# Routed feed-forward stage: the expert choice before the low-rank input, and the shared expert's output products between the last down products

## The edit

VectorE does the choice of the experts and their weights first and the split low-rank input xs after it (xs was first). TensorE turns the probabilities after the first half of the shrink products, turns the weights ahead of item 1 instead of after it, and makes no filling products before the first use of ws. ScalarE copies the turned weights ahead of the second relu, and VectorE makes ws right after item 0's h. At the end the shared expert's output products of tiles 1 and 3 stand behind the down product of expert 14, those of tiles 0 and 2 behind that of expert 15, and no longer in front of each tile's grow products; of the six filling products behind the last down product five are left.

```diff
@@ -1331,6 +1331,9 @@
                 act.activation(x_hi[:, :], xl_bank[:, :], ACT.Copy).then_inc(s_xhi, 1)
 
                 for n in range(ITEMS2 + 2):
+                    if n == 1:
+                        act.wait_ge(s_wTf, 1)
+                        act.activation(wT_hi[:, :], misc[0:2 * E2, :], ACT.Copy).then_inc(s_wThi, 1)
                     if n < ITEMS2:
                         if not dve_relu(n):
                             act.wait_ge(s_g, n + 1)
@@ -1341,9 +1344,6 @@
                         if n >= 2:
                             act.wait_ge(s_qu, n - 1)
                         act.activation(q[:, n % 2, :], r[:, n % 2, :], ACT.Square).then_inc(s_q, 1)
-                    if n == 1:
-                        act.wait_ge(s_wTf, 1)
-                        act.activation(wT_hi[:, :], misc[0:2 * E2, :], ACT.Copy).then_inc(s_wThi, 1)
                     if n >= 2:
                         m = n - 2
                         act.wait_ge(s_h, m + 1)
@@ -1373,10 +1373,6 @@
                 def step(ins):
                     tally(ins, s_step)
                     tally.settle(s_step)
-
-                dve.wait_ge(s_xhi, 1)
-                dve.scalar_tensor_tensor(xs[:, :], x_hi[:, :], keep_x[:, 0:1], xl_bank[:, :], ALU.mult, ALU.add)\
-                   .then_inc(s_xs, 1)
 
                 def choose():
 
@@ -1407,6 +1403,9 @@
 
                 choose()
                 weigh()
+                dve.wait_ge(s_xhi, 1)
+                dve.scalar_tensor_tensor(xs[:, :], x_hi[:, :], keep_x[:, 0:1], xl_bank[:, :], ALU.mult, ALU.add)\
+                   .then_inc(s_xs, 1)
                 for n in range(ITEMS2):
                     dve.wait_ge(s_u, n + 1)
                     dve.wait_ge(s_q, n + 1)
@@ -1416,13 +1415,12 @@
                         dve.tensor_tensor(h[:, 0, :], q[:, 0, :], u_bank[0][:, :], ALU.mult).then_inc(s_h, 1)
                         dve.wait_ge(s_h, 1)
                         dve.engine_nop().then_inc(s_qu, 1)
+                        dve.wait_ge(s_wThi, 1)
+                        dve.wait_ge(s_const, 1)
+                        dve.scalar_tensor_tensor(ws[0:2 * E2, :], wT_hi[:, :], keep_w[:, 0:1], misc[0:2 * E2, :],
+                                                 ALU.mult, ALU.add).then_inc(s_ws, 1)
                     else:
                         dve.tensor_tensor(qu[:, n % 2, :], q[:, n % 2, :], u_bank[n % 2][:, :], ALU.mult).then_inc(s_qu, 1)
-                        if n == 1:
-                            dve.wait_ge(s_wThi, 1)
-                            dve.wait_ge(s_const, 1)
-                            dve.scalar_tensor_tensor(ws[0:2 * E2, :], wT_hi[:, :], keep_w[:, 0:1], misc[0:2 * E2, :],
-                                                     ALU.mult, ALU.add).then_inc(s_ws, 1)
                         if dve_relu(n + 1) and n + 1 < ITEMS2:
                             dve.wait_ge(s_g, n + 2)
                             dve.tensor_scalar(r[:, (n + 1) % 2, :], g_bank[(n + 1) % 2][:, :], 0.0, None, ALU.max)\
@@ -1467,13 +1465,12 @@
                 for k in range(KH):
                     ins = both(misc[0:E2, :], "router", E2, k, prep.hi[:, k, :], prep.lo[:, k, :], k == 0, k == KH - 1)
                 ins.then_inc(s_lg, 1)
-                for k in range(KH):
-                    ins = both(xl_bank[:, :], "shrink", P, k, prep.hi[:, k, :], prep.lo[:, k, :], k == 0, k == KH - 1)
-                ins.then_inc(s_xl, 1)
+                both(xl_bank[:, :], "shrink", P, 0, prep.hi[:, 0, :], prep.lo[:, 0, :], True, False)
                 pe.wait_ge(s_prT, 1)
                 for t in range(NT):
                     ins = pe.transpose(misc[:, t * E2:(t + 1) * E2], probT[:, t * P:(t + 1) * P], ident[0:E2, 0:E2])
                 ins.then_inc(s_pt, 1)
+                both(xl_bank[:, :], "shrink", P, 1, prep.hi[:, 1, :], prep.lo[:, 1, :], False, True).then_inc(s_xl, 1)
 
                 def weights_turned():
                     pe.wait_ge(s_wt, 1)
@@ -1482,10 +1479,17 @@
                         ins = pe.transpose(misc[0:2 * E2, t * P:(t + 1) * P], twice, ident[:, :])
                     ins.then_inc(s_wTf, 1)
 
+                def shared_down(t):
+                    wait_low(pe, "shared_down", 0, HID)
+                    tok = slice(t * P, (t + 1) * P)
+                    three_pass(pe, v_bank[t][:, 0:HID], s_hi[:, tok], s_lo[:, tok],
+                               wcol(w_hi, "shared_down", 0, HID), wcol(w_lo, "shared_down", 0, HID), True, False)
+
                 for n in range(ITEMS2 + LAG):
                     if n < ITEMS2:
                         gb, ub = g_bank[n % 2], u_bank[n % 2]
                         if n == 1:
+                            weights_turned()
                             pe.wait_ge(s_xs, 1)
                         if n:
                             wait_low(pe, "routed", n - 1, 2 * HID2)
@@ -1502,12 +1506,8 @@
                                 pe.matmul(bk[:, :], wcol(w_hi, "routed", 2 * (n - 1) + which), xs[:, :], start=True, stop=False)
                                 ins = pe.matmul(bk[:, :], wcol(w_lo, "routed", 2 * (n - 1) + which), xs[:, :], start=False, stop=True)
                             ins.then_inc(full, 1)
-                        if n == 1:
-                            weights_turned()
-
                     if 2 <= n <= ITEMS2:
                         if n == 2:
-                            keep_clock(pe, acc_bank[:, :], w_hi[:, 0:512], 4)
                             pe.wait_ge(s_ws, 1)
                         if n > 3:
                             pe.wait_ge(s_h, n - 2)
@@ -1525,14 +1525,22 @@
                                   skip_group_check=True)
                         pe.matmul(acc_bank[:, :], dn, h_lo[:, m % RING, :], start=False, stop=(m == E2),
                                   skip_group_check=True).then_inc(s_d, 1)
-                keep_clock(pe, misc[:, :], w_hi[:, 0:512], 6)
+                        if m == E2 - 2:
+                            pe.wait_ge(*relu_done(ITEMS2 - 2))
+                            shared_down(1)
+                            pe.wait_ge(s_qu, ITEMS2 - 1)
+                            shared_down(3)
+                        if m == E2 - 1:
+                            pe.wait_ge(*relu_done(ITEMS2 - 1))
+                            shared_down(0)
+                            pe.wait_ge(s_qu, ITEMS2)
+                            shared_down(2)
+                keep_clock(pe, misc[:, :], w_hi[:, 0:512], 5)
                 pe.wait_ge(s_alo, 1)
                 wait_low(pe, "grow", 0, HID)
                 for t in range(NT):
                     out = v_bank[t][:, 0:HID]
                     tok = slice(t * P, (t + 1) * P)
-                    three_pass(pe, out, s_hi[:, tok], s_lo[:, tok],
-                               wcol(w_hi, "shared_down", 0, HID), wcol(w_lo, "shared_down", 0, HID), True, False)
                     ins = three_pass(pe, out, a_hi[:, tok], a_lo[:, tok], wcol(w_hi, "grow", 0, HID),
                                      wcol(w_lo, "grow", 0, HID), False, True)
                     ins.then_inc(s_v, 1)
```

## The computation

```python
x2 = x.reshape(-1, d)
shared = x2 @ sw1.T * _sqrelu(x2 @ swg.T) @ sw2.T
xl = x2 @ Wdown.T
probas = jax.nn.sigmoid(x2 @ Wg.T)
_, idx = jax.lax.top_k(probas + biases, K)
p = jnp.take_along_axis(probas, idx, axis=-1)
p = p / p.sum(-1, keepdims=True) * SCALE
w_dense = jnp.zeros((T, E), x2.dtype).at[jnp.arange(T)[:, None], idx].add(p)
acc = jnp.zeros_like(xl)
for e in range(E):
    ye = xl @ rw1[e].T * _sqrelu(xl @ rwg[e].T) @ rw2[e].T
    acc = acc + w_dense[:, e:e + 1] * ye
out = shared + acc @ Wup.T
```

## The kernel as it stood

| | before |
|---|---|
| time, median of 3 | 268.7 us |
| the profiled execution's own time | 268.58 us |
| span of its slowest core (core 3) | 266.9 us |
| spans of all cores | 264.8 to 266.9 us |
| TensorE busy (share of the span) | 232.8 us (87%) |
| VectorE busy | 169.1 us (63%) |
| ScalarE busy | 157.0 us (59%) |
| GpSimd busy | 135.1 us (51%) |
| granted TensorE clock, 119 to 120 us, core 3 | 0.50 |
| granted TensorE clock, 119 to 120 us, cores 0, 1, 2, 5 | 1.00 |

### Its profile

How to read it: one execution, slowest core, us unless ns; L and a number is a source line. 1 busy time by engine, 2 the same in 40 slices (tenths; PEclk the granted TensorE clock), 3 DMA queues, 4 the chain that set the end, 5 groups by cost and what they waited for, 6 DMA issues and landing times. The chain is left out here.

```text
span 266.9 us, 4390 instructions; the slowest of 8 cores (264.8 to 266.9 us)
## 1 busy us (share of the span) xinstructions
PE 232.8 (87%) x1535; PEld 192.2 (72%) x1535; DVE 169.1 (63%) x360; ACT 157.0 (59%) x307; POOL 135.1 (51%) x172
## 2 busy tenths in 40 slices
PE   7793999989659999679899799988999889999971
PEld 7682887788547566548659545466999789999971
DVE  3782135986856999976547524365437967776764
ACT  6548367243745678683535898846596275567421
POOL 5041922536601976575692264483772545785302
PEclk9999599999999999988999999999999999999998
DMA  6994000000000000000079920000003456350001
GB/s 172 355 321 164 1 2 2 0 0 2 0 2 2 0 1 0 0 1 2 0 206 295 336 111 4 0 2 2 0 2 109 147 218 227 74 174 2 1 0 39
DMA packets 3333, 19.88 MB, mean 74 GB/s; under 512 B 1008, under 2 KB 1264, under 8 KB 2032
## 3 DMA queue, kind: packets, MB, share of 16 engines
q1 hardware_dynamic: 3312, 19.61, 22.3%
HBM read 19.34 MB, written 0.26 MB: 73 GB/s over the span
## 5 line engine op out<-in xcount | busy, mean ns | idle before, releaser
L86 PE MATMUL ffn_bank<-ffn_xT_hi,all_w_lo 128*128 128x256 f32 (+2 forms) x136 | 39.3, 289 | 0.0
L320 POOL TENSOR_TENSOR all_w_lo<-all_w,third_w_hi 128x512 fp32r<-128x512 f32 x16 | 22.3, 1425 | 14.9 <-ACT third_w_hi L316 14.9
L320 POOL TENSOR_TENSOR all_w_lo<-all_w,ffn_w_hi 128x512 fp32r<-128x512 f32 x16 | 22.1, 1413 | 14.5 <-ACT ffn_w_hi L316 14.5
L437 ACT ACTIVATE ffn_h_hi<-ffn_h 128x512 fp32r<-128x512 f32 x16 | 10.1, 632 | 28.2 <-DVE ffn_h L519 28.2
L86 PEld LDWEIGHTS ffn_bank<-ffn_xT_hi,all_w_lo 128*128 128x128 f32 (+1 forms) x136 | 25.4, 187 | 0.6
L1299 POOL TENSOR_TENSOR ffn_h_lo<-ffn_h,ffn_h_hi 128x512 fp32r<-128x512 f32 x14 | 18.9, 1353 | 8.0 <-ACT ffn_h_hi L1353 7.9
L84 PE MATMUL ffn_bank<-ffn_xT_hi,ffn_w_hi 128*128 128x256 f32 x64 | 18.3, 287 | 2.0 <-DVE ffn_h L519 2.0
L891 POOL TENSOR_TENSOR attn_at<-attn_at,attn_tri 128x256 f32<-128x256 f32 (+1 forms) x12 | 10.9, 917 | 17.8 <-ACT attn_at L951 17.8
L84 PE MATMUL ffn_bank<-ffn_xT_hi,third_w_hi 128*128 128x256 f32 x64 | 18.3, 286 | 1.1 <-DVE ffn_xT_lo L250 0.7
L522 DVE TENSOR_TENSOR ffn_h_lo<-ffn_h,ffn_h_hi 128x512 fp32r<-128x512 f32 x16 | 11.7, 734 | 11.2 <-ACT ffn_h_hi L437 11.2
L85 PE MATMUL ffn_bank<-ffn_xT_lo,third_w_hi 128*128 128x256 f32 x64 | 18.1, 283 | 0.0
(11 more groups left out here) (376 smaller groups left out, 768.0 us busy)
## 6 DMA issues: line engine op xcount, KB each, us to landing
all_w<-w SPq DMA_DIRECT2D x8, 1536.0 KB, 8.8
all_w<-w SPq DMA_DIRECT2D x1, 3216.0 KB, 18.5
attn_staged<-w SPq DMA_DIRECT2D x3, 512.0 KB, 8.5
all_w<-w SPq DMA_DIRECT2D x1, 1024.0 KB, 20.1
all_x<-x SPq DMA_DIRECT2D x2, 256.0 KB, 3.5
attn_staged<-w SPq DMA_DIRECT2D x1, 280.0 KB, 6.4
out<-all_x SPq DMA_DIRECT2D x2, 128.0 KB, 1.7
all_carry<-carry SPq DMA_DIRECT2D x1, 0.5 KB, 9.6
```

The source lines that it names most:

```text
L86: return pe.matmul(out, w_lo, x_hi, start=False, stop=stop, skip_group_check=True)
L320: return eng.tensor_tensor(self.lo[:, at, cols], self.staged[:, at, cols], self.hi[e % len(self.hi)][:, cols], ALU.subtract)
```

## Forecast, written ahead of the run

VectorE was taken to set the pace between the routed stage's start and end; start, end and tail summed to -0.35 + 1.1 - 0.4 = +0.35 us. Forecast 269.1 us, 267.8 to 270.3 us in 8 of 10.

## Timing with the edit

Change in run time: +0.64%.

The changed kernel takes 270.8 us (median of five runs, 270.3 to 274.11) against 268.7 us before; the ratio is 1.0064, with a 95% interval of 1.0035 to 1.0092. Timed again later, together with the experiments, it took 269.99 us against 268.69 us: 1.0036, interval 1.0012 to 1.006. It is slower by 0.4 to 0.6%. In some runs some cores have a lowered clock for a long stretch and the whole run is longer; the ratios leave these runs out.

The account below looks back on a forecast made before the run.

Parts of the forecast that it names:

- The end costs 1.1 us and gives back 0.4 us: Stage's end: six shared products ahead of each of the last two down products delay the accumulator 1.1 us; tail regains 0.4.
- The start gains 0.35 us: Start of routed stage: choice about 1.5 us earlier, second relu delayed 0.35 us by ScalarE's copy; loop gains about 0.35 us.
- Neither case gets the upper hand: Slowest core, stage's end: clock falls to 0.50 again, about 270.2 us, or is spared, about 268.2 us; neither favoured.
- the 270.2 us written: Time if the slowest core's clock falls again at the stage's end, twelve products costing about 2 us rather than 1.1.

## Looking back

### Why the prediction missed the time

- **The main cause.** Twelve products of the shared expert's output stand ahead of the last two down products, whose operands are nearly ready, and delay the accumulator that everything behind waits for: the wait from the last low part (the remainder of the last item's result) to the accumulator's high part goes from 0.82 to 2.03 us on cores at full clock and from 1.65 and 1.77 us to 3.56 us on cores whose clock is down there. With only the reordered start the kernel took 268.73 us, that of before 268.69 us; with the end as well 269.99 us, and 269.81 us with five more filling products in the tail (the stage's end, up to the next stage's transposes), which left no fall of the clock there. With the same twelve products behind the last down product and the five more filling products it took 268.52 us against 268.84 us. Moved without the filling it stayed at 269.93 us, by another loss: the stage was 0.5 us shorter than before on cores at full clock, but the clock fell in the tail and stood at 0.81 in most of the last stage on four cores.
- **"The end costs 1.1 us and gives back 0.4 us"** (the delay by the twelve products, and what the tail saves without them) was right in mechanism and size: 1.21 us and 0.35 us, at full clock.
- **"The start gains 0.35 us"** was mis-sized: 0.17 us (14.11 to 13.94 us from the first transposes to the third item's square-times-up). The second relu came 0.5 us later, counted from the first transposes, and not 0.35 us, and not for the reason given: it was not ScalarE's copy of the turned weights that held it but the gate product that it reads, which itself ended 0.5 us later (10.5 against 10.0 us from the first transposes), as TensorE turns the weights ahead of it. So the stage grew by 0.70 us at full clock (55.15 to 55.85 us) where 0.35 us was summed.
- **"Neither case gets the upper hand"**, TensorE's clock falling to 0.50 or not falling at the stage's end, is the step that failed first. The time is that of the slowest of eight cores, and before the change two cores already had the fall; in each of the two profiled executions of the changed kernel four had it. So the price to take was the one with the fall on both sides, 56.19 to 57.35 us or 1.2 us, not the middle of two cases. It had been priced: about 2 us for the products against the 1.8 us measured. By the prediction's own terms that case adds up to 268.7 - 0.35 + 2 - 0.4 = 269.95 us, not the 270.2 us written; about 270 us should have been the likeliest time. With the products in their new place four, four and five of eight cores had this fall in the three profiled executions, with the products elsewhere two or three in four; whether the change makes it more frequent is not shown by so few.
- **The tail was left out.** Work that left the tail was counted as a gain of VectorE's time alone. It also kept TensorE busy: idle ahead of the next stage went from 1.29 to 2.33 us, the clock fell there on four of eight cores, and those cores took 136.35 to 136.87 us behind the stage, the other four 135.60 to 135.94 us; the fall itself made them 0.85 to 0.93 us late by 141 us. The slowest core of the first profiled execution was one of them: 136.87 us behind the stage against 135.62 us on the slowest of before. Its routed stage took 57.83 us against 56.19 us, with a fall of the clock in the loop over the items, at 110 to 113 us, a case that the prediction did not have; and it came to the stage 0.68 us sooner. 1.25 + 1.64 - 0.68 = 2.2 us, the difference of the spans. Filling the tail with five more products took the falls in the tail away, but moved the median by 0.18 us only (269.99 to 269.81 us), since five cores still had the fall at the stage's end.
- **The direction of the forecast time held; the range did not**: 270.3 us was its upper end, 270.8 us was measured. The most weight (0.40) stood on a time within 0.3% of before, and 0.6% was measured. In the later timing the changed kernel was 1.3 us slower rather than 2.1 us; the intervals of the two ratios overlap, and what the difference between the two timings is made of stays open.

### What to carry to other kernels

Before putting independent work into a gap of an engine, look which of the two sides of the gap is late: ahead of an operation whose operands are nearly ready it delays the chain; right behind that operation, in the wait for the next engines, it showed no cost here (0.82 us of wait, as before). Work taken out of a tail leaves a hole, and filling products that were counted for the old tail have to be counted anew (26 to 31 here). On eight cores, take the price of the slowest core's case: a fall of the clock at the stage's end hit two to five cores of eight in each of the seven profiled executions here.

### What the runs showed of the hardware

A lowered clock of 0.81 came in the last stage without any change there, in stretches of very different cost. In the first execution of the changed kernel it held for 15 to 31 us on four cores without the fall in the tail and cost them at most 0.3 us (135.6 to 135.95 us behind the stage; 135.6 to 135.8 us before). With the products moved and the tail filled it held for 14 to 29 us on all eight cores, and two of them took 136.4 and 136.9 us with no fall in the tail; on the slower one VectorE stood idle for 0.77 us at 255 us, waiting for a product. Both had also stood at 0.50 for some 3 us at 212 to 216 us, but so had three cores of the kernel before that took 135.65 to 135.70 us. For some 49 us, with the products moved and the tail not filled, it held on the four cores whose clock had also fallen in the tail, and the part behind the stage took 3.1 to 3.6 us more than on the other four cores of the same execution: 0.8 to 0.9 us of this stood at 141 us, behind the tail, and 2.5 us or more came after 250 us. Runs with a core under a mean clock of 0.95 were 8 of 10 then; on the same chip they were 1 of 10 for the changed kernel as it is, which also has the falls in the tail, and 4 of 28 for the kernel before. Why moving twelve products made that stretch so frequent, and why it went with the fall in the tail on these cores, was not tested. With the tail filled such runs were 3 of 10, on another chip, where the kernel before had 2 of 13.

The Trainium skill, "TensorE: Matmul & The Clock Gate", Part 1, tells of a limiter that takes a whole die to 13/16 of the clock when three of its cores run dense products. The figure agrees (0.81); the extent does not: here cores 2 and 3 of one die and 4 and 5 of the other had it while the other four cores stood at 1.00 in the same stretch, and the measurement decides.
